# Block 14's dispatch among the first expert tiles, block 15's routing two tiles later, and the second-layer transposes of a block in one group

### What does this kernel compute?

```python
def _L0_attn_ref(x, Wq, bq, Wk, bk, Wv, bv, Wo, bo):
    Q, K, V = proj(Wq, bq), proj(Wk, bk), proj(Wv, bv)
    scores = jnp.einsum('nqhd,nkhd->nhqk', Q, K) * scale
    out = jnp.einsum('nhql,nlhd->nqhd', softmax(scores), V)
    ...
def _L0_ffn_ref(x, Wg, We):
    gate = jax.nn.softmax(jnp.einsum('btd,de->bte', x, Wg), axis=-1)
    top_val, top_idx = jax.lax.top_k(gate, K)
    top_w = top_val / (jnp.sum(top_val, axis=-1, keepdims=True) + 1e-09)
    x_experts = jnp.einsum('btd,edm->btem', x, We)
    x_sel = jnp.take_along_axis(x_experts, top_idx[..., None], axis=2)
    return jnp.sum(x_sel * top_w[..., None], axis=2)
x = x + _L0_attn_ref(_layernorm(x), ...)
x = x + _L0_ffn_ref(_layernorm(x), Wg, We)
```

### What does the change do?

GpSimd issues two of the eight dispatches of block 14, then the first scatter-adds, with one of the other six dispatches behind each of tiles 0 to 5. Four small transfers that mark each scatter-add semaphore once move from the head of the second stage to the start of the kernel. The steps of block 15's routing come one to two tiles later, and so do the splits of the later experts' weights. In each block of the first stage the four transposes of the normalised rows are done in a row, the first two into the two banks that hold the product with V, the last two into the banks that the output projection uses; two projections that stood apart follow each other, and ScalarE's copies are put in the matching order.

```diff
--- before.py
+++ after.py
@@ -62,7 +62,8 @@
 SLOTS = 4
 PR_RING, Y_RING, X_RING, BODY = 3, 4, 6, 12
 EARLY = 3 * BODY
-LOWERED_BEHIND = (8, 10, 26, 28, 30, 32)
+LOWERED_BEHIND = (9, 11, 28, 30, 32, 34)
+AHEAD_OF_TILES = 2
 
 
 CAP = TOK + P
@@ -255,7 +256,7 @@
         self.step = sb("step", [P, NE])
 
 
-def mixing_stage(nc, block, sem, sb, mem, x, wqkvT, bqkv, woT, bo, wg, we, identity, consts, first, late, qkv, xs, out):
+def mixing_stage(nc, block, sem, sb, mem, x, wqkvT, bqkv, woT, bo, wg, we, identity, consts, first, late, qkv, xs, marks, out):
     OUTS = 3 * C
     LN_STEPS = 2 * TPB + 1 + 4 + TPB
     G_STEPS = 6 + 2 * TPB + 9
@@ -304,6 +305,13 @@
             return pr[:, 0, 0:P], pr[:, 1, 0:RK]
         return flat[:, 0:P], flat[:, BANK:BANK + RK]
 
+
+    pv_banks = [pv[:, OCT // 2 * i:OCT // 2 * (i + 1)].rearrange("p t c w -> p (t c w)") for i in range(2)]
+
+    def t2_bank(r, c):
+        if isinstance(r, int) and r >= NB - 2:
+            return gp[:, 0 if r == NB - 1 else c % 2, :]
+        return pv_banks[c] if c < 2 else gp[:, c % 2, :]
 
     id_in = sem("id_in")
     w_in = [sem(f"w_in{w}") for w in range(3)]
@@ -596,8 +604,7 @@
             act.wait_ge(t2_ready, r * C + c + 1)
             if not (known(r) and r == 0 and c < 2):
                 act.wait_ge(lg_ready, r * C + c - 1)
-            bank = 0 if known(r) and r == NB - 1 else c % 2
-            nc.scalar.copy(xT2[:, c % 2].rearrange("p t r -> p (t r)"), gp[:, bank, :]).then_inc(xT2_done, 1)
+            nc.scalar.copy(xT2[:, c % 2].rearrange("p t r -> p (t r)"), t2_bank(r, c)).then_inc(xT2_done, 1)
 
         def gate_exponentials(r):
             act.wait_ge(gt, r * G_STEPS + 3)
@@ -632,11 +639,11 @@
             if projects:
                 evacuate(p, 4)
             exponentials(b, 1)
+            if projects:
+                evacuate(p, 5)
             if routes:
                 keep_chunk(r, 2)
                 keep_chunk(r, 3)
-            if projects:
-                evacuate(p, 5)
             upper_a(b, 0)
             if projects:
                 evacuate(p, 6)
@@ -747,10 +754,17 @@
             put(b, 0)
             weights(b, 1)
             put(b, 1)
-            if routes:
+            if known(b) and b == NB - 1:
+                pool.wait_ge(diag_pool, NB * NU)
+                for n in range(AHEAD_OF_TILES):
+                    dispatch_one(NB - 2, n // TOPK, n % TOPK)
+            elif routes:
                 dispatch(b - 1)
 
         pool.memset(kdi[:, :, :, :], 0.0).then_inc(k_zero, 1)
+        pool.wait_ge(id_in, 16)
+        for r in range(Y_RING):
+            pool.dma_start(marks[r:r + 1, :], ident[0:1, 0:NE]).then_inc(mem.tile_added[r], 16)
         pool.wait_ge(w_lo_done, C + 1)
         pool.memset(diag[:, :, :, :], 0.0).then_inc(diag_zero, 1)
         pool.wait_ge(diag_zero, 1)
@@ -1287,6 +1301,8 @@
             pe.wait_ge(diag_pool, b * NU + u + 1)
             if not (known(b) and b == 0 and u == 0):
                 pe.wait_ge(a_lo, b * NU + u)
+            if u == 0 and not (known(b) and (b == 0 or b == NB - 1)):
+                pe.wait_ge(xT2_done, (b - 1) * C + 2)
             for t in range(OCT):
                 for a in range(NA):
                     mm = pe.matmul(pv[a * D:(a + 1) * D, t, :, :], v4[:, a, t, :], diag[:, t * NA + a, :, :],
@@ -1316,6 +1332,10 @@
                 pe.wait_ge(xT2_done, r * C + c)
             elif last:
                 pe.wait_ge(added, NB * TPB)
+            elif not (known(r) and r == NB - 2):
+                if c == 0:
+                    pe.wait_ge(a_lo, (r + 1) * NU)
+                    pe.wait_ge(xT_lo, (r + 2) * C + C)
             elif c >= 2:
                 pe.wait_ge(xT2_done, r * C + c - 1)
             else:
@@ -1324,7 +1344,7 @@
                 if c == 0:
                     pe.wait_ge(ln2, r * LN_STEPS + LN_STEPS - TPB + t + 1)
                 mm = pe.transpose(
-                    gp[:, 0 if last else c % 2, t * P:(t + 1) * P], xn2[:, t, c * P:(c + 1) * P], ident[:, :])
+                    t2_bank(r, c)[:, t * P:(t + 1) * P], xn2[:, t, c * P:(c + 1) * P], ident[:, :])
             mm.then_inc(t2_ready, 1)
 
         def logits(b, r, c):
@@ -1388,17 +1408,13 @@
             if attends:
                 scores(b, 1, 0, OCT)
             if routes:
-                transpose2(r, 0)
-                transpose2(r, 1)
+                for c in range(C):
+                    transpose2(r, c)
             if projects:
-                project(p, 4, 5)
+                project(p, 4, 6)
             if routes:
                 logits(b, r, 0)
                 logits(b, r, 1)
-                transpose2(r, 2)
-                transpose2(r, 3)
-            if projects:
-                project(p, 5, 6)
             if attends:
                 times_v(b, 0)
             if routes:
@@ -1433,7 +1449,7 @@
                 op_ready=op_ready, x1_out=x1_out, listed=listed, padded=padded)
 
 
-def experts_stage(nc, block, sem, sb, mem, mixed, xs, marks, out):
+def experts_stage(nc, block, sem, sb, mem, mixed, xs, out):
     xin, both, weight, xT, yout, ident = mem.ex_x, mem.both, mem.weight, mem.ex_xT, mem.ex_y, mem.ident
     w_hi, w_lo, tp, fo = mem.w_hi, mem.w_lo, mem.ex_tp, mem.ex_fo
     tile_row, tile_expert, tile_new, tile_ef = mem.tile_row, mem.tile_expert, mem.tile_new, mem.tile_ef
@@ -1450,7 +1466,7 @@
     xT_lo = sem("x_xT_lo")
     fo_ready = sem("x_fo_ready")
     y_done = sem("x_y_done")
-    added = [sem(f"x_added{r}") for r in range(Y_RING)]
+    added = mem.tile_added
     carried = sem("x_carried")
     STEPS = E_TILES // BODY
     AHEAD = PR_RING - 1
@@ -1496,8 +1512,8 @@
                 steps["store_x1"](LAST, 1)
             if n == 5:
                 steps["store_x1"](LAST, 0)
-            if 20 <= n < 20 + NE:
-                steps["store_pad"](n - 20)
+            if 21 <= n < 21 + NE:
+                steps["store_pad"](n - 21)
             if n == EARLY - X_RING - 1:
                 sp.wait_ge(mixed["padded"], 16 * NE)
                 for u in range(NU):
@@ -1531,11 +1547,11 @@
                 compute_op=ALU.add).then_inc(added[r % Y_RING], 16)
 
         def between(n):
-            if 16 <= n < 16 + len(ROUTES):
-                steps["dispatch_one"](LAST, *ROUTES[n - 16])
-
-        for r in range(Y_RING):
-            pool.dma_start(marks[r:r + 1, :], ident[0:1, 0:NE]).then_inc(added[r], 16)
+            if AHEAD_OF_TILES + n < len(ROUTES):
+                steps["dispatch_one"](LAST - 1, *ROUTES[AHEAD_OF_TILES + n])
+            if 18 <= n < 18 + len(ROUTES):
+                steps["dispatch_one"](LAST, *ROUTES[n - 18])
+
         for r in range(Y_RING):
             pool.wait_ge(added[r], 16)
         pool.wait_ge(mixed["tb"], FIRST_TABLE)
@@ -1552,9 +1568,9 @@
         def between(n):
             if n == 4:
                 steps["root2"](LAST)
-            if 9 <= n < 9 + C:
-                steps["keep_chunk"](LAST, n - 9)
-            if n == 15:
+            if 11 <= n < 11 + C:
+                steps["keep_chunk"](LAST, n - 11)
+            if n == 17:
                 steps["gate_exponentials"](LAST)
             if n in LOWERED_BEHIND:
                 steps["upper_expert"](2 + LOWERED_BEHIND.index(n))
@@ -1594,23 +1610,23 @@
                 steps["normalise_last"]()
             if n == 3:
                 steps["lower_expert"](1)
-            if n == 5:
+            if n == 7:
                 steps["apply2"](LAST)
             if n in LOWERED_BEHIND:
                 steps["lower_expert"](2 + LOWERED_BEHIND.index(n))
-            if n == 12:
+            if n == 14:
                 steps["score_experts"](LAST)
-            if n == 14:
+            if n == 16:
                 steps["choose"](LAST)
-            if n == 16:
+            if n == 18:
                 steps["place_last"]()
-            if n == 18:
+            if n == 20:
                 chain.append(steps["count_tiles"](1))
-            if n == 20:
+            if n == 22:
                 steps["list_experts"](1, chain[0])
-            if n == 22:
+            if n == 24:
                 steps["list_ids"](1, chain[0])
-            if n == 24:
+            if n == 26:
                 steps["list_places"](1, chain[0])
 
         chain = []
@@ -1655,11 +1671,11 @@
             mm.then_inc(fo_ready, 1)
 
         def between(n):
-            if 7 <= n < 7 + C:
-                steps["transpose2"](LAST, n - 7)
-            if 8 <= n < 8 + C:
-                steps["logits"](LAST + 1, LAST, n - 8)
-            if n == 16:
+            if 9 <= n < 9 + C:
+                steps["transpose2"](LAST, n - 9)
+            if 10 <= n < 10 + C:
+                steps["logits"](LAST + 1, LAST, n - 10)
+            if n == 18:
                 steps["count_chosen"](LAST)
 
         pe.wait_ge(mixed["tb"], FIRST_TABLE)
@@ -1683,8 +1699,9 @@
             def sb(name, shape, dt=F32):
```

(5 more changed lines are left out.)

### What did one profiled run look like?

One profiled execution on the slowest core, in us unless ns is written; L12 is line 12 of the kernel. 1 busy time (PEld: TensorE's weight loads), 2 busy tenths in 40 slices (PEclk: granted clock), 3 DMA queues, 4 the chain that ended last, 5 costly groups with the idle time before them and its releaser, 6 DMA issues.

```text
span 1421.4 us, 31190 instructions
## 1 busy us (share of the span) xinstructions
PE 1366.9 (96%) x10480; PEld 1119.1 (79%) x10481; DVE 891.1 (63%) x2237; ACT 556.1 (39%) x967; POOL 478.3 (34%) x338
## 2 busy tenths in 40 slices
PE   6999999999999999999999999875999999999996
PEld 5888888888888888888888888664788888888885
DVE  5458566676676765866767667584787555555553
ACT  4436355364454553635545436331222111111110
POOL 3012232223322323223122232214475544444543
PEclk9999999999999999999999999978999999999998
DMA  6865767768678667576775765848999888888885
GB/s 223 224 167 171 231 192 214 212 187 264 205 215 246 179 221 204 171 241 194 206 222 151 236 205 147 246 129 258 194 254 198 162 171 162 170 166 156 171 166 81
DMA packets 208026, 277.62 MB, mean 195 GB/s; under 512 B 16417, under 2 KB 115105, under 8 KB 205089
## 3 DMA queue, kind: packets, MB, share of 16 engines
q1 hardware_dynamic: 178096, 206.52, 50.7%
q0 software_dynamic: 29808, 69.49, 22.6%
HBM read 133.01 MB, written 142.93 MB: 194 GB/s over the span
## 4 chain that ended last, share of the span: by engine, by line
PE 94%; issue 3%; DVE 1%; ACT 1%; POOL 1%; DMA 0%; POOLq 0%
PE p_pr L1258 36%; PE p_sc L1651 18%; PE p_gp L1308 12%; PE p_pr L1651 9%; PE p_sc L1274 4%; PE p_pv L1292 4%; PE p_pv L1630 3%; PE p_gp L1240 3%; PE p_gp L1326 2%; PE p_pr L1630 1%; PE p_sc L1344 1%; POOL xs_scratch L732 1%; PE p_sc L1308 1%; DMA s_xin<-x 0%; ACT s_diag L583 0%
## 5 line engine op out<-in xcount | busy, mean ns | idle before, releaser
L1258 PE MATMUL p_pr<-s_xT,s_w_split 128*128 128x512 f32 x2304 | 547.9, 394 | 1.0 <-ACT s_outs L559 1.0
L1258 PEld LDWEIGHTS p_pr<-s_xT,s_w_split 128*128 128x128 f32 x2304 | 427.4, 188 | 94.5 <-issue 6.1
L1529 POOL DMA_INDIRECT out<-s_ex_y,s_row_of x135 | 212.9, 1577 | 211.8 <-issue 128.3
L1651 PE MATMUL p_sc<-s_w_hi,s_ex_xT 128*128 x720 | 248.1, 406 | 18.1 <-DVE s_ex_xT L1573 18.1
L714 POOL TENSOR_TENSOR s_wts<-s_wts,s_total 128x1024 f32<-128x1024 f32 x32 | 75.6, 2364 | 426.2 <-DVE s_total L811 426.2
L732 POOL DMA_INDIRECT xs_scratch<-s_xn,s_slot x128 | 129.0, 1008 | 215.1 <-DVE s_slot L945 173.9
L1308 PE MATMUL p_gp<-s_wo,s_a_split 128*128 128x512 f32 x744 | 176.3, 393 | 2.5 <-DVE s_a_split L834 2.5
L1651 PEld LDWEIGHTS p_sc<-s_w_hi,s_ex_xT 128*128 128x128 f32 x720 | 136.5, 190 | 45.5 <-issue 18.6
L1308 PEld LDWEIGHTS p_gp<-s_wo,s_a_split 128*128 128x128 f32 x744 | 141.4, 190 | 32.6 <-DVE s_a_split L834 2.9
L1651 PE MATMUL p_sc<-s_w_lo,s_ex_xT 128*128 x360 | 141.5, 393 | 0.0
L1550 ACT CAST s_ex_xT<-p_pv 128x512 fp32r<-128x512 f32 x90 | 52.8, 588 | 220.6 <-PE p_pv L1630 220.6
(11 more groups left out here) (181 smaller groups left out, 1757.0 us busy)
## 6 DMA issues: line engine op xcount, KB each, us to landing
s_ex_x<-xs_scratch SPq DMA_DIRECT2D x135, 260.0 KB, 3.1
s_xin<-x SPq DMA_DIRECT2D x16, 1024.0 KB, 5.5
q_scratch<-s_outs SPq DMA_DIRECT2D x64, 256.0 KB, 6.1
s_q<-q_scratch SPq DMA_DIRECT2D x64, 256.0 KB, 4.3
k_scratch<-s_outs SPq DMA_DIRECT2D x64, 256.0 KB, 4.4
s_kdi<-k_scratch SPq DMA_DIRECT2D x64, 256.0 KB
v_scratch<-s_outs SPq DMA_DIRECT2D x64, 256.0 KB, 3.3
s_v<-v_scratch SPq DMA_DIRECT2D x64, 256.0 KB, 4.4
```

The costliest lines, as they stand in the source:

```text
L1258: mm = pe.matmul(pr[:, o % 2, :], w_split[:, sp_, w, c, f:f + P], xT[:, mp, c, :], start=(n == 0), stop=(n == 3 * C - 1))
L1529: pool.indirect_dma_start(out, bass.IndirectOffsetOnAxis(row_of[:, r:r + 1].bitcast(U32), 0), yout[:, r % Y_RING, :], None, compute_op=ALU ...
L1651: mm = pe.matmul(fo[r % PR_RING], xT[:, r % PR_RING, s_, c, :], w.rearrange("p e m -> p (e m)"), start=(k == 0), stop=(k == 3 * C - 1))
```

### What were the times without the change?

| what | us |
|---|---|
| median of 3 runs | 1424.67 (1423.23 to 1426.84) |
| the profiled execution, its own time | 1423.18 |
| its span | 1421.4 |
| TensorE busy in the span | 1366.9 (96%) |
| VectorE busy | 891.1 (63%) |
| ScalarE busy | 556.1 (39%) |
| GpSimd busy | 478.3 (34%) |

### What happened to the run time?

The edit saved 1.1% of the run time.

| | before | after |
|---|---|---|
| median, us | 1423.95 (1422.11 to 1426.84, 4 runs) | 1407.51 (1407.24 to 1410.97, 4 runs) |
| ratio | | 0.9892 (0.9879 to 0.9905) |
| the profiled execution, its span, us | 1421.4 | 1409.2 |
| TensorE busy, mean granted clock | 1366.9, 0.985 | 1362.9, 0.989 |

The change takes 1.08% off the time, 15.4 us by the ratio. The profiled execution of after is the slowest of its four (1410.97 us where the other three took 1407.24 to 1407.79), so its trace shows 12.2 us of gain, and the waits that it shows between the expert tiles are likely longer than in the other three.

The account below looks back on a forecast made before the run. TensorE was taken to bound the kernel, with one hole among the first expert tiles. Hole with its clock 18.9 + mixing blocks 3.0 - new wait 3 = 18.9 us gained, so 1405.8 us, range 1400 to 1414.

Parts of the forecast that it names:

- the chain of waits: First expert tiles: dispatches and marks delay the first scatter-add, VectorE waits 20.41 us for its landing, TensorE stands 17.08 us.
- How much earlier the first scatter-add starts: GpSimd before the expert tiles: 7.8 us earlier from six dispatches moved behind scatter-adds, some 11 us without marks and their wait.
- The hole opens fully, 18.9 us: First expert tiles: TensorE's 17.08 us stand and 1.8 us of low clock after it both vanish, 18.9 us gained.
- 3 us for a new wait: Expert tiles: block 15's normalisation waits for the sixth interleaved dispatch to land and holds VectorE meanwhile, charged 3 us.
- 7.8 us of earliness: GpSimd at the expert tiles: six dispatches behind scatter-adds, 1.3 us each with pause, bring the first scatter-add 7.8 us earlier.
- The mixing blocks, 3.0 us: 13 mixing blocks: two projections of 12 matmuls become one run of 24, 0.23 us a block, 3.0 us in all.
- one entry into a projection (0.23 us): Each mixing block: projections of 3.02 and 2.99 us, each entered from small matmuls, become one run of 5.78 us.
- The feared slowing: Mixing blocks: transposes in attention banks delay V's product or its copies 1.9 us a block, 24.7 us, giving 1430.5; slower 0.03.
- the sum of 18.9 us: Whole kernel: 18.9 for the hole plus 3.0 for the blocks less 3 for the new wait, giving 1405.8 us.

### Why was the prediction right?

The time came out within the forecast range, and the chain of waits was the one forecast. But two terms of the sum were mis-sized, and that they partly cancel is luck.

**The main cause.** Of the 15.4 us gained, 4 to 5 come from the order of the small matmuls in the mixing blocks, and about 10.5 from moving the four mark transfers off GpSimd's way to its first scatter-add. With the marks alone put back behind the first two dispatches the kernel took 1418.0 us instead of 1407.5, as long as with the new order in the blocks alone (1417.8). So the interleaved dispatches and the later routing of block 15, which that kernel kept, gave nothing without the move of the marks; the later routing was not run by itself. The marks carry almost no data, yet they took 7.8 us (median) from issue to landing before the change and 9.4 us in that experiment. Before the change GpSimd waited for that landing (the last mark landed at 986.0 us, the first scatter-add started at 987.9), behind it VectorE waited for the first scatter-add, and TensorE stood 17.08 us for VectorE.

**What bounds the kernel there.** The prediction said that TensorE bounds it, that the mixing blocks have no idle time and that one hole stands open among the first tiles, at the end of the chain marks, first scatter-add, output buffer, TensorE. Right: the earlier the first scatter-add came, counted from the start of tile 0, the shorter TensorE stood at tile 7. It came after 32.7 us before the change (17.1 us idle), after 29.7 with four expert loads moved later (13.7), after 23.6 with the change but the marks late (10.7), after 21.2 with all dispatches first and the marks early (8.1), and after 13.9 with the change (1.3). That the mixing blocks have no idle time holds from 100 to 900 us; in the last block, from 910 to 950 us, TensorE has four longer waits, 12.1 us in all, and the change leaves that as it is.

**How much earlier the first scatter-add starts.** The prediction said 7.8 us for the six dispatches behind scatter-adds and some 11 for the marks. From the first dispatch to the first scatter-add it was 29.9 us before, 18.2 with all eight dispatches first and the marks early, and 10.9 after: 11.6 for the marks and 7.3 for the dispatches. Right in both sizes; what the second is worth comes below.

**The hole opens fully, 18.9 us, less 3 us for a new wait: net 15.9 us at the tiles.** This term was too large: the tiles gave some 11 us over the runs (the gain less that of the blocks), and 6.4 in the profiled execution, the slowest of its four (tile 20 started 24.0 us late before and 17.6 after, counted from tile 0 and against 3.20 us a tile). The hole at tile 7 did nearly vanish, and by tile 8 the trace was 17.2 us ahead of before beside what the blocks had gained; by tile 15 it had given 10.8 us back. The step that failed is the price of the new wait. The prediction named it rightly (block 15's normalisation must wait for the sixth interleaved dispatch) but sized it at 3 us. The last dispatch ended on GpSimd at 983.27 and VectorE could go on at 990.32, 7 us later; TensorE stood 5.76 us before block 15's transposes, and its clock was at 0.66 of full from 990 to 1000 us, so that it came from the start of the next tile to that of the one behind it in 5.9 us, where an undisturbed tile takes 3.2 (some 0.9 of the difference is work for block 15). To this come 3.5 us in three waits ahead of it, which the prediction did not count: VectorE could go on only 8.15 us after the start of the first scatter-add, where it was 5.15 us before, with the DMA engines full (0.99 to 1.08 in the stretches from 960 to 990 us).

**Interleaving pays.** The prediction counted 7.8 us of earliness as gain. That was too much: with all eight dispatches ahead of the first scatter-add and everything else as after, the kernel took 1409.1 us, and the ratios to before overlap (0.9910, 0.9894 to 0.9925, against 0.9892, 0.9879 to 0.9905), which leaves 2.6 us for the interleaving, not clear of nothing. The interleaved dispatches open the hole at tile 7 but land last, and the wait for them takes most of the place of the hole.

**What the lateness after the hole hangs on.** Moving block 15's routing two more tiles back took the wait for the normalisation away and won nothing: 1410.1 us, with TensorE waiting 3.7 and 1.5 us for tile loads instead. Moving 4 MB of expert loads out of that stretch brought the landing of tile loads from 10.2 to 4.6 us and of scatter-adds from 8.8 to 6.5, and the time to 1406.8 us, not different from after by its interval. Both fit a stretch in which landings of transfers set the pace rather than one order on GpSimd, but neither settles what the rest is.

The Trainium skill, "DMA: Bandwidth & Descriptors", section "Anatomy of one DMA — SWDGE (gpsimd) path", puts the fixed cost of a transfer issued from GpSimd at about 2.0 us, most of it the confirmation that the last byte has landed. By that rule the marks would, as an estimate, have been a matter of 2 us; the measured 7.8 and 9.4 us behind dispatches, and 5.7 us at the start of the kernel, where they are now, decide otherwise for this case.

**The mixing blocks, 3.0 us.** Too small: a block takes 57.19 us instead of 57.58, which is 5.1 us in 13 blocks, and with this order alone the kernel took 1417.8 us against 1422.8. The prediction counted one entry into a projection (0.23 us), and the trace shows it (5.67 us from the start of the joined projections to the next step, 5.88 for the two before). It adds a second seam: the first pair of gate logits takes 0.46 us before the product with V begins (529.62 to 530.08), where it took 0.57 us before the transposes that used to follow (471.05 to 471.62 us in the trace before). The feared slowing, that the transposes in the two banks of the product with V hold it back, did not come: TensorE has no wait between 100 and 900 us after the change either.

So two errors of opposite sign, some 5 us too much at the tiles and 1 to 2 too little in the blocks, let the sum of 18.9 us come near the measured 15.4 (by the ratio; 16.4 by the medians). The forecast of 1405.8 us stands beside 1407.5, closer than its terms.

### What carries over to other kernels?

A transfer that moves almost nothing still costs its landing when someone waits for it: look in the trace for the pause behind a small transfer on the queue that also carries the heavy ones, and issue it where nobody waits yet. When a hole has two causes in a row on one engine, price them apart; here either half of the reordering moved the first scatter-add by 7 to 12 us, but only the marks shortened the kernel clear of the noise, since most of what was interleaved came back as a wait for its own landing. And where the DMA engines were full, a wait that was taken out showed up at the next consumer of a transfer, so a step that waits for the last of several transfers is to be priced with the landing time of the crowded stretch (7 us here) and not with the issue alone.

### What did the runs show of the hardware beyond that?

- Four transfers of almost no data, issued by GpSimd, took 7.0 to 8.4 us to land behind eight indirect ones (DMA share 1.02 and 0.57 in the stretches 970 to 980 and 980 to 990 us), 5.5 to 6.5 with four expert loads moved away (0.74 and 0.39 in the same stretches), 9.3 to 9.6 behind two indirect ones (0.94 in the stretch 960 to 970 us), and 5.1 to 9.2 at the start of the kernel after. Not every landing is in the traces; these are the recorded ones.
- In every kernel GpSimd pauses 5.8 to 7.4 us between the first and the second dispatch of block 14, and the profile shows nothing that it waited for. It lies ahead of the first scatter-add, the change leaves it as it was, and its cause was not looked for.
